# Distance attention: its first norm taken in, one block of keys first, last sums and denominators divided among engines, weights quantised in the last steps

## The chip, the cores and the metric

The kernel runs on one core of a Trainium2 chip. The metric is the device time of one execution in microseconds; a lower time is better. A core has TensorE (PE in the rows; PEld is its loading of weights), VectorE (DVE), ScalarE (ACT), GpSimd (POOL), and SyncE (SP), which here only issues DMAs. The engines run their own instruction lists and wait for each other by semaphores.

## The reference, cut to what matters

A residual stream x of 2048 rows of 128 goes through four layers, each behind a layer norm: distance attention, an FP4 feed forward, causal attention and a Fourier feed forward. The change touches the first norm, the distance attention and the start of the FP4 layer:

```
P = X @ W_in + b_in                      # 16 heads: Q, K, V, G of 64 each
d2 = |q|^2 + |k|^2 - 2 q.k
W = (1e-4 + sqrt(max(d2, 0)))^-2
W = W / (1e-4 + sum(W))
H = G * (W @ V);   x = x + H @ W_out + b_out
# then x = x + fp4_linear(silu(gate) * up), with
# fp4_quant_dequant(w): per 16 numbers, scale = max|w| / 6, nearest point of the FP4 grid
```

## The kernel before

Before the attention there are three blocks, each of which all engines leave together: the loads of x and the constants, `layer_norm` (line 45), which writes the turned rows `xnT`, and `add_row` (line 1834), which adds the output bias to x on VectorE. Then `distance_attention` (line 101) is one block.

It works on heads in pairs. A step `s` is one block of 512 queries of one of 8 pairs, so there are 32 steps; a unit is one tile of 128 keys within it, 16 to a step, 512 in all. The chain of a unit `g` goes over all engines:

- PE `distances` (L418, L419): four matmuls give -d2/2 of 128 keys by 2 x 512 queries in one of two PSUM buffers.
- DVE `clip` (L578): scales and clips it into `weights`, a ring of 24 units.
- ACT: square root of 4 units at a time (L463), after 16 units a change of the function table, and ln and exp of the same 16 units in spans of 4, 4 and 8 (L471, L473), which makes (eps + d)^-2. A batch is 16 units, one step.
- PE `mix` (L434): weights times values into `mixed`, 19 units behind the distances (`LAG`) in PE's own list: distances(g), mix(g - 19), then a piece.
- POOL (L494, L498): the sum over the 16 units of a step, unit by unit, for the denominators.

A unit's place in the ring is free when mix and sum are done with it. Between units, PE and DVE do pieces at fixed places of a step (`pieces_of`, line 197): K and Q, the projections of the next keys and queries, split into a high and a low part on DVE (`keys_high`, `keys_rest`, `queries_high`, `queries_rest`); NK and NQ, their squared norms (`norms` on PE, `rank_four` on DVE); V, values; and, two steps behind, D (denominators, `total`, L364), G (gates), O (output projection) with `denominator`, `invert`, `apply_gate` and `add_out` on DVE. The SP queue moves K and Q parts into the layout of the matmuls; keys go through a store in HBM (`store_k_*`, then `load_k`).

Before its first unit the block does everything of pair 0: all four key blocks with norms and values, then query block 0 (`ahead`, line 191). DVE also quantises the three weight matrices of the FP4 layer there, 30 instructions (`quantise`, line 610) that use ring places 20 to 23. PE, ACT and DVE wait for `primed`, the end of POOL's memsets.

After the last unit, two more rounds of pieces finish steps 30 and 31: PE waits for POOL's last sum, multiplies it by ones, DVE inverts in four reciprocals, gates, PE projects, DVE adds into x. Then `fp4_feed_forward` begins with a block of its own: statistics of all 16 tiles of x on DVE, and the square root on ACT.

## Time and profile before

| | us |
|---|---|
| median of 3 runs | 2852.45 (2850.94 to 2854.27) |
| the profiled execution | 2852.25 |
| its span, first to last instruction | 2850.3 |
| ACT busy in the span | 1895.0 |
| PE busy | 2514.2 |
| DVE busy | 1813.5 |
| POOL busy | 1777.0 |
| granted TensorE clock, mean | 0.924 |

Of the span, 75 us pass before the first distance matmul, the 512 units take until ACT's last exp at 1593.8, and the block ends at 1624.0. The rest (FP4 layer, causal attention, Fourier layer) is touched at its very start only. A busy share is an average over stages; the timeline of one stretch tells which engine is waited for in it.

### The profile page before, as it was taken

To read this page: it belongs to the slowest core of one execution; us is meant where nothing else is said; L and a number is where in the kernel's file an instruction comes from. 1 tells how busy PE (TensorE), PEld (TensorE's weight loads), DVE (VectorE), ACT (ScalarE), POOL (GpSimd) and SP (SyncE) were. 2 spreads that over 40 slices of the span, in tenths; PEclk is the share of its full clock that TensorE was granted. 3 is DMA by queue.
4 is the path that set the end of the run, shared out by engine and by line. 5 is a ranking of instruction groups with operands and counts; after the bars stand their busy time and mean duration, and the time that the engine had idled before them with its cause. 6 is when DMAs were issued, how large, how long until landed. Compare 5 with 4: busy or idle time off the path is not lost. (4 is left out here: it accounts for less than half of the span.)

```text
span 2850.3 us, 29000 instructions
## 1 busy us (share of the span) xinstructions
PE 2514.2 (88%) x10104; PEld 1201.7 (42%) x10104; DVE 1813.5 (64%) x2559; ACT 1895.0 (66%) x1277; POOL 1777.0 (62%) x807
## 2 busy tenths in 40 slices
PE   4789998999998989998988485789999999999997
PEld 2333333334343434343333162345555455555553
DVE  6667676767676767676655374556665655656552
ACT  0699999999999999999999431223433333333343
POOL 0277777777777777777777522245656565655664
PEclk7899999999999999999999676799999999999997
DMA  4212122131221211311200003231222222222200
GB/s 136 59 38 80 36 67 50 40 80 34 51 68 36 72 46 40 80 36 46 57 12 12 8 1 89 56 72 40 56 52 45 63 51 57 51 49 53 49 20 20
DMA packets 87315, 143.02 MB, mean 50 GB/s; under 512 B 15219, under 2 KB 20851, under 8 KB 87171
## 3 DMA queue, kind: packets, MB, share of 16 engines
q1 hardware_dynamic: 87170, 141.17, 20.7%
q8 instruction: 81, 1.33, 0.2%
q14 instruction: 64, 0.52, 0.1%
HBM read 37.68 MB, written 27.28 MB: 23 GB/s over the span
## 5 line engine op out<-in xcount | busy, mean ns | idle before, releaser
L498 POOL TENSOR_TENSOR da_sums<-da_sums,da_weights 128x1024 f32<-128x1024 f32 x448 | 1069.2, 2387 | 171.3 <-ACT da_weights L473 134.4
L578 DVE TENSOR_SCALAR da_weights<-da_scores 128x1024 f32<-128x1024 f32 x512 | 625.3, 1222 | 371.4 <-PE da_scores L419 369.7
L1512 ACT ACTIVATE ca_weights<-ca_scores 128x512 f32<-128x512 f32 (+3 forms) x640 | 309.7, 532 | 621.4 <-PE ca_scores L1470 351.2
L434 PE MATMUL da_mixed<-da_weights,da_values 128*64 128x512 f32 x2048 | 593.6, 662 | 145.2 <-ACT da_weights L473 145.2
L1616 POOL TENSOR_TENSOR ca_sums<-ca_sums,ca_weights 128x1024 f32<-128x1024 f32 (+3 forms) x264 | 520.4, 1971 | 251.1 <-ACT ca_weights L1512 243.5
L418 PE MATMUL da_scores<-da_q_high,da_k_both 128*128 128x512 f32 x1024 | 517.2, 505 | 9.2 <-DMA da_q_low<-da_aux 5.8
L463 ACT ACTIVATE da_weights<-da_weights 128x4096 f32<-128x4096 f32 x128 | 456.4, 3614 | 101.4 <-DVE da_weights L578 101.0
L1667 DVE TENSOR_REDUCE ca_maxima<-ca_found 128x1 f32<-128x512 f32 (+3 forms) x640 | 367.8, 606 | 176.0 <-PE ca_found L1393 101.8
L471 ACT ACTIVATE da_weights<-da_weights,da_eps 128x4096 f32<-128x4096 f32 (+1 forms) x96 | 464.8, 4842 | 0.4
L473 ACT ACTIVATE da_weights<-da_weights 128x4096 f32<-128x4096 f32 (+1 forms) x96 | 457.0, 4760 | 9.1 <-ACT da_weights L471 0.4
L419 PE MATMUL da_scores<-da_q_low,da_k_both 128*128 128x512 f32 x1024 | 417.6, 408 | 0.0
L418 PEld LDWEIGHTS da_scores<-da_q_high,da_k_both 128*128 128x128 f32 x1024 | 200.9, 196 | 334.0 <-issue 274.3
L1485 PE MATMUL ca_mixed<-ca_weights,ca_values 128*64 128x512 f32 (+3 forms) x1280 | 305.7, 556 | 0.0
L1393 PE MATMUL ca_found<-ca_k_both,ca_q_high 128*128 128x512 f32 (+3 forms) x640 | 262.1, 464 | 24.3 <-DMA ca_q_high<-ca_top 19.3
L1468 PE MATMUL ca_scores<-ca_q_high,ca_k_both 128*128 128x512 f32 (+3 forms) x640 | 267.6, 419 | 13.0 <-DMA ca_q_low<-ca_aux 13.0
L434 PEld LDWEIGHTS da_mixed<-da_weights,da_values 128*64 128x64 f32 x2048 | 107.9, 142 | 349.1 <-issue 181.3
L494 POOL TENSOR_TENSOR da_sums<-da_weights 128x1024 f32<-128x1024 f32 x32 | 75.7, 2365 | 269.5 <-issue 172.4
L1470 PE MATMUL ca_scores<-ca_q_low,ca_k_both 128*128 128x512 f32 (+3 forms) x640 | 235.6, 368 | 0.0
L419 PEld LDWEIGHTS da_scores<-da_q_low,da_k_both 128*128 128x128 f32 x1024 | 203.0, 198 | 59.8 <-issue 35.4
L1393 PEld LDWEIGHTS ca_found<-ca_k_both,ca_q_high 128*128 128x128 f32 x640 | 120.3, 197 | 156.9 <-DVE ca_maxima L1667 91.3
L1613 POOL TENSOR_TENSOR ca_sums<-ca_weights 128x1024 f32<-128x1024 f32 x24 | 57.1, 2381 | 189.0 <-ACT ca_weights L1512 183.0
L1366 PE MATMUL ca_side<-xnT,ca_head_w 128*128 128x512 f32 x256 | 138.1, 638 | 21.9 <-DVE ca_rest L1651 9.9
(165 smaller groups left out, 2490.8 us busy)
## 6 DMA issues: line engine op xcount, KB each, us to landing
k_store<-da_top SPq DMA_DIRECT2D x128, 128.0 KB
da_k_both<-k_store SPq DMA_DIRECT2D x32, 512.0 KB
da_q_high<-da_top SPq DMA_DIRECT2D x128, 128.0 KB
ca_k_both<-ca_top SPq DMA_DIRECT2D x128, 128.0 KB, 2.3
ca_q_high<-ca_top SPq DMA_DIRECT2D x128, 128.0 KB, 2.3
k_store<-da_rest SPq DMA_DIRECT2D x64, 128.0 KB
da_q_low<-da_rest SPq DMA_DIRECT2D x64, 128.0 KB
ca_k_both<-ca_rest SPq DMA_DIRECT2D x64, 128.0 KB, 2.3
```

Of the source, the lines that this page charges most:

```text
L418: pe.matmul(out, k_both[:, half, 0, keys], q_high[:, s % 2, half, :], start=True, stop=False)
L419: last = pe.matmul(out, k_both[:, half, 1, keys], q_low[:, s % 2, half, :], start=False, stop=True)
L434: last = pe.matmul(mixed[rows, t % 2, :], values[:, p % 2, c, rows], weights[:, u % RING, half * QB:(half + 1) * QB], start=c == 0, stop=c ...
L463: act.activation(w, w, ACT.Sqrt).then_inc(rooted, PIECE)
L471: act.activation(w, w, ACT.Ln, bias=eps[:, 0:1]).then_inc(logged, 1)
L473: act.activation(w, w, ACT.Exp, scale=-2.0).then_inc(weighed, span)
L498: pool.tensor_tensor(total, total, weights[:, u % RING, :], ALU.add).then_inc(summed, 1)
L578: dve.tensor_scalar(weights[:, g % RING, :], scores[:, g % 2, :], -2.0, 0.0, ALU.mult, ALU.max).then_inc(clipped, 1)
L1393: last = pe.matmul(out[:, 0:many * P], q_high[:, t % SLOTS, h, i * P:(i + 1) * P], k_both[:, p % 2, h, 0, at * P:(at + many) * P], start=T ...
L1512: act.activation(weights[:, g % RING, h, c0:QB], scores[:, k % BANKS, c0:QB], ACT.Exp, scale=SCALE).then_inc(weighed, 1)
L1616: pool.tensor_tensor(total, total, new, ALU.add).then_inc(summed, 1)
L1667: dve.tensor_reduce(maxima[:, t % 2, h, i, at // 4:at // 4 + 1], found[:, n % FINDS, 0:many * P], AX.X, ALU.max).then_inc(found_free, 1)
```

## The change

- The first norm moves into the attention block, one block of 4 tiles at a time (`normalise(b)` on DVE, `flip(b)` on PE, root and copy on ACT). x is loaded in four DMAs, one for each block. Its scratch lies in ring places 14 to 18. The bias row is added by POOL, four instructions during the sums of step 1.
- Before the first unit only key blocks 0 and 1 and query block 0 of pair 0 are made; blocks 2 and 3, their values and the values of blocks 0 and 1 become pieces of step 0. Step 1 gets two key blocks of pair 1 instead of one. Keys of pair 0 go from SBUF straight into `k_both`, without the store in HBM.
- ACT's first batch of 16 becomes batches of 4, 4 and 8.
- The last step: ACT's last span of 8 becomes 4, 2 and 2. POOL sums the first 10 of its 16 units, DVE units 506 to 509, and PE takes the last two units, DVE's sum and POOL's sum together by matmuls with ones. The reciprocal is exp(-ln(.)) on ACT, and the gate is multiplied on DVE beside it.
- The 30 quantising instructions move to units of the last three steps (from unit 9 of step 29); the weights lie in places of `values` that are free by then.
- The statistics of x for the next norm are made in the attention block: of 12 tiles before the last sums, of 4 after the last addition.

The core of the diff:

```diff
-    BATCH = 16
+    BATCHES = (4, 4, 8) + (16,) * (STEPS - 1)
     PIECE = 4
-    SPANS = (4, 4, 8)
+    SPANS = {4: (4,), 8: (4, 4), 16: (4, 4, 8)}
...
+    SCRATCH_FROM = 16
...
+    FP4_LEVEL = 3
+    FP4_STEP = STEPS - 3
+    FP4_BEHIND = (PAIRS - 1) * BLOCKS * UNITS
+    fp4_places = [values[:, 0, 4 * n:4 * n + 4, :].rearrange("p t d -> p (t d)") for n in range(4)]
...
+        return [("K", 0, 0), ("Q", 0), ("NK", 0, 0), ("NQ", 0), ("K", 0, 1), ("NK", 0, 1)]
...
+        if s == STEPS:
+            return {4: ("D", s - 2), 5: ("G", s - 2), 9: ("G", s - 1), 10: ("O", s - 2)}
+        if s == STEPS + 1:
+            return {2: ("D", s - 2), 3: ("O", s - 2)}
+        if s == 0:
+            return {2: ("K", 0, 2), 4: ("NK", 0, 2), 6: ("K", 0, 3), 8: ("NK", 0, 3), 9: ("V", 0, 0), 10: ("Q", 1),
+                    11: ("V", 0, 1), 12: ("V", 0, 2), 13: ("NQ", 1), 14: ("V", 0, 3)}
+        if s == 1:
+            return {0: ("K", 1, 0), 2: ("NK", 1, 0), 5: ("K", 1, 1), 7: ("NK", 1, 1), 9: ("Q", 2), 11: ("NQ", 2),
+                    13: ("V", 1, 0), 14: ("V", 1, 1)}
         p, j = divmod(s, BLOCKS)
-        found = {}
...
+    POOL_UNITS, DVE_UNITS = TOTAL - 6, TOTAL - 2
...
+    def weights_there(u):
+
+        if u >= TOTAL - PIECE:
+            return u + 2 if u % 2 == 0 else None
+        return u + PIECE if u % PIECE == 0 else None
...
+                    if p == 0:
+                        sp.dma_start(k_both[rows, half, kind, cols].bitcast(F32),
+                                     top[rows, :].bitcast(F32)).then_inc(k_loaded[b], 16)
+                    else:
+                        sp.dma_start(k_store[p % 2, rows, half, kind, cols],
+                                     top[rows, :].bitcast(F32)).then_inc(k_stored[b], 16)
...
+        sp.dma_start(identity, constants[0][1]).then_inc(loaded_c, 16)
+        load_x(0)
+        load_w(0)
+        load_x(1)
         sp.dma_start(table[:, :], table_in).then_inc(loaded_t, 16)
-        for p in range(2):
...
+        store_k_top(0, 0)
+        store_k_rest(0, 0)
+        move_q_top(0)
+        move_q_rest(0)
         sp.wait_ge(primed, 1)
-        for b in range(BLOCKS):
+        store_k_aux(0, 0)
+        move_q_aux(0)
+        for b in range(1, BLOCKS):
             store_k_top(0, b)
...
+            if s == FP4_STEP:
+                sp.wait_ge(mixing, FP4_BEHIND)
+                for n, (parts, width) in enumerate(FP4_SHAPES):
+                    sp.dma_start(fp4_places[n][0:parts, 0:width], fp4_in[n]).then_inc(fp4_loaded, 16)
...
+                pe.wait_ge(summed, POOL_UNITS)
+                pe.wait_ge(last_summed, DVE_UNITS - POOL_UNITS - 1)
+                pe.wait_ge(weighed, TOTAL)
+                parts = [sums[:, t % 2, :], last_sum] + [weights[:, u % RING, :] for u in range(DVE_UNITS, TOTAL)]
+            for n, part in enumerate(parts):
+                for half in range(2):
+                    last = pe.matmul(out[half * DH:(half + 1) * DH, :], ones[:, :], part[:, half * QB:(half + 1) * QB],
+                                     start=n == 0, stop=n == len(parts) - 1)
...
+        flip(0)
+        run_piece(("K", 0, 0))
+        run_piece(("Q", 0))
+        flip(1)
+        run_piece(("NK", 0, 0))
+        run_piece(("NQ", 0))
+        run_piece(("K", 0, 1))
+        run_piece(("NK", 0, 1))
...
+                if g in (2, 3):
+                    flip(g)
...
+        act.preload_act_table_set(SQRT_SET)
+        for b in range(BLOCKS):
+            act.wait_ge(have_moments, 4 * b + 4)
+            act.activation(std[:, 4 * b:4 * b + 4], moments[:, 4 * b:4 * b + 4, 1], ACT.Sqrt,
+                           bias=ln_eps).then_inc(have_std, 1)
+            act.wait_ge(have_flipped, 4 * b + 4)
+            act.activation(xnT[:, b * QB:(b + 1) * QB], mixed[:, b % 2, :], ACT.Copy).then_inc(have_xnT, 1)
...
+        for batch in BATCHES:
+            if first:
+                act.preload_act_table_set(SQRT_SET)
...
+            for span in LAST_SPANS if first + batch == TOTAL else SPANS[batch]:
...
+        act.activation(scaled[:, :], side[:, bank, :], ACT.Ln, bias=eps[:, 0:1]).then_inc(last_logged, 1)
+        act.wait_ge(last_logged, 1)
+        act.activation(scaled[:, :], scaled[:, :], ACT.Exp, scale=-1.0).then_inc(last_inverted, 1)
...
+            if t == 1 and c % 4 == 0:
+                add_row(c // 4)
...
+        def normalise(b):
+            dve.wait_ge(loaded_x[b], 16)
+            for t in range(4 * b, 4 * b + 4):
+                dve.bn_stats(stats[:, t, :], x[:, t, :]).then_inc(have_stats, 1)
+            for t in range(4 * b, 4 * b + 4):
+                dve.wait_ge(have_stats, t + 1)
+                dve.bn_aggr(moments[:, t, :], stats[:, t, :]).then_inc(have_moments, 1)
+            dve.wait_ge(have_std, b + 1)
+            dve.reciprocal(rstd[:, 4 * b:4 * b + 4], std[:, 4 * b:4 * b + 4]).then_inc(have_rstd, 1)
+            dve.wait_ge(have_rstd, b + 1)
+            for t in range(4 * b, 4 * b + 4):
+                dve.tensor_scalar(xn[:, t, :], x[:, t, :], moments[:, t, 0:1], rstd[:, t:t + 1],
+                                  ALU.subtract, ALU.mult).then_inc(have_rows, 1)
...
+        def sum_last(u):
+            dve.wait_ge(weighed, DVE_UNITS if u >= TOTAL - PIECE else TOTAL - PIECE)
+            if u == POOL_UNITS + 1:
+                first = weights[:, POOL_UNITS % RING, :]
+            else:
+                dve.wait_ge(last_summed, u - POOL_UNITS - 1)
+                first = last_sum
+            dve.tensor_tensor(last_sum, first, weights[:, u % RING, :], ALU.add).then_inc(last_summed, 1)
...
+        def gate_last():
+            bank, n = bank_of(("G", LAST))
+            dve.wait_ge(side_free[bank], n + 1)
+            dve.wait_ge(mixing, TOTAL)
+            dve.tensor_tensor(full[:, :], full[:, :], mixed[:, LAST % 2, :], ALU.mult).then_inc(last_gated, 1)
+            dve.wait_ge(last_gated, 1)
+            dve.wait_ge(last_inverted, 1)
+            dve.tensor_tensor(scaled[:, :], scaled[:, :], full[:, :], ALU.mult).then_inc(scaled_done, 1)
...
+        normalise(0)
+        normalise(1)
+        dve.wait_ge(loaded_w[0], 16)
+        keys_high(0, 0)
+        keys_rest(0, 0)
         queries_high(0)
         queries_rest(0)
+        dve.wait_ge(loaded_t, 16)
+        rank_four(("NK", 0, 0), add_k, keep_k)
         rank_four(("NQ", 0), add_q, keep_q)
+        keys_high(0, 1)
+        keys_rest(0, 1)
+        normalise(2)
+        rank_four(("NK", 0, 1), add_k, keep_k)
+        normalise(3)
         for s in range(STEPS + 2):
...
+                if s == FP4_STEP and c >= 9 or FP4_STEP < s < STEPS and c not in (4, 10, 12, 14):
+                    quantise_some(1)
...
+        stats_of(range(12))
+        bias_last()
+        for u in range(POOL_UNITS + 1, DVE_UNITS):
+            sum_last(u)
+        gate_last()
+        add_out(LAST)
+        stats_of(range(12, 16))
...
-        for t in range(TILES):
-            dve.bn_stats(stats[:, t, :], x[:, t, :]).then_inc(have_stats, 1)
-        for t in range(TILES):
-            dve.wait_ge(have_stats, t + 1)
-            dve.bn_aggr(moments[:, t, :], stats[:, t, :]).then_inc(have_moments, 1)
```

ACT's list at its start. Before, one batch of sixteen units stands ahead of the first table change back:

```order
L463 ACTIVATE da_weights<-da_weights 128x4096 [waits da_clipped] x4
L464 ACT_TABLE_LOAD
L471 ACTIVATE da_weights<-da_weights,da_eps 128x4096 [waits da_rooted]
L473 ACTIVATE da_weights<-da_weights 128x4096 [waits da_logged]
L471 ACTIVATE da_weights<-da_weights,da_eps 128x8192 [waits da_rooted]
L473 ACTIVATE da_weights<-da_weights 128x8192 [waits da_logged]
L459 ACT_TABLE_LOAD
```

Now the batch is four units, and the norm's roots and copies stand ahead of it:

```order
L592 ACTIVATE xnT<-da_mixed 128x512 [waits da_have_flipped]
L601 ACTIVATE da_weights<-da_weights 128x4096 [waits da_clipped,da_primed]
L602 ACT_TABLE_LOAD
L608 ACTIVATE da_weights<-da_weights,da_eps 128x4096 [waits da_rooted]
L610 ACTIVATE da_weights<-da_weights 128x4096 [waits da_logged]
L597 ACT_TABLE_LOAD
L601 ACTIVATE da_weights<-da_weights 128x4096 [waits da_clipped]
```

The first exp stands behind four units and not behind sixteen (the block of 4 is there twice, then one of 8).

DVE's list ahead of the first clip (the last line of each piece). Before, the end of key block 3, its values and query block 0:

```order
L560 SCALAR_TENSOR_TENSOR da_aux<-da_square,da_table,da_side 128x512
L648 TENSOR_TENSOR da_weights<-da_weights,da_fp_scale 128x352
L568 TENSOR_TENSOR da_values<-da_side,da_head_w 128x512
L540 TENSOR_SCALAR da_full<-da_side,da_head_w 128x512
L541 TENSOR_SCALAR da_top<-da_side,da_head_w 128x512
L546 SCALAR_TENSOR_TENSOR da_square<-da_side,da_head_w,da_full 128x512
L549 SCALAR_TENSOR_TENSOR da_rest<-da_side,da_head_w,da_top 128x512
L558 TENSOR_SCALAR da_square<-da_side,da_table 128x512
L578 TENSOR_SCALAR da_weights<-da_scores 128x1024
```

Now the end of key block 1 with the norms of x blocks 2 and 3 around it:

```order
L707 SCALAR_TENSOR_TENSOR da_rest<-da_side,da_head_w,da_top 128x512
L667 BN_STATS da_weights<-x 128x6 x4
L670 BN_AGGR da_weights<-da_weights 128x2 x4
L672 RECIPROCAL da_weights<-da_weights 128x4
L675 TENSOR_SCALAR da_weights<-x,da_weights 128x128 x4
L735 TENSOR_SCALAR da_square<-da_side,da_table 128x512
L737 SCALAR_TENSOR_TENSOR da_aux<-da_square,da_table,da_side 128x512
L754 TENSOR_SCALAR da_weights<-da_scores 128x1024 x3
L698 TENSOR_SCALAR da_full<-da_side,da_head_w 128x512
```

Two key blocks, all values and the quantising are gone from ahead of the first clip, and the norm has come in.

DVE's list at the end of the attention. Before:

```order
L586 TENSOR_SCALAR da_scaled<-da_side 128x512
L593 RECIPROCAL da_scaled<-da_scaled 128x128 x4
L598 TENSOR_TENSOR da_scaled<-da_mixed,da_scaled 128x512
L601 SCALAR_TENSOR_TENSOR da_scaled<-da_side,da_head_o,da_scaled 128x512
L608 TENSOR_TENSOR x<-x,da_side 128x512
L1842 UNCONDITIONAL_BRANCH
```

Now, for the last step:

```order
L809 BN_STATS da_weights<-x 128x6 x12
L812 BN_AGGR moments<-da_weights 128x2 x12
L792 TENSOR_SCALAR da_full<-da_side,da_head_o 128x512
L787 TENSOR_TENSOR da_weights<-da_weights 128x1024 x3
L799 TENSOR_TENSOR da_full<-da_full,da_mixed 128x512
L802 TENSOR_TENSOR da_scaled<-da_scaled,da_full 128x512
L820 TENSOR_TENSOR x<-x,da_side 128x512
L809 BN_STATS da_weights<-x 128x6 x4
L812 BN_AGGR moments<-da_weights 128x2 x4
```

Three sums and 12 tiles of statistics have come ahead of the last gate, and the four reciprocals have left DVE.

## Rows read from the trace of the kernel before

**Rows 1.** Stretches: busy us (instructions) of each engine, granted clock, DMA.
```profile
core 0: us, PE busy (x) PEld busy (x) DVE busy (x) ACT busy (x) POOL busy (x), PEclk, DMA share, GB/s
187.00:1549.00 1362.00, 1248.20 (x4548) 534.61 (x4546) 965.08 (x1045) 1318.90 (x350) 1038.90 (x436) 0.94 0.21 50
```

**Rows 2.** ACT's waits in 187:1549: in total, times, longest.
```profile
ACT da_weights L463 <- DVE da_weights L578: 33.1, 28, 1.9
```

**Rows 3.** Timeline of ACT: start, us, instruction, [idle before <- releaser].
```profile
85.72 3.62 ACT L463 ACTIVATE da_weights<-da_weights 128x4096 f32<-128x4096 f32 x1 [56.89 <-DVE da_weights L578]
112.53 3.71 ACT L471 ACTIVATE da_weights<-da_weights,da_eps 128x4096 f32<-128x4096 f32 x1
116.34 3.62 ACT L473 ACTIVATE da_weights<-da_weights 128x4096 f32<-128x4096 f32 x1
...
141.45 1.28 ACT L459 ACT_TABLE_LOAD   x1
...
187.11 1.28 ACT L459 ACT_TABLE_LOAD   x1
...
1586.79 7.03 ACT L473 ACTIVATE da_weights<-da_weights 128x8192 f32<-128x8192 f32 x1
```

**Rows 4.** Timeline, the first norm and the first projection.
```profile
8.70 3.19 DVE L68 BATCH_NORM_STATS2 ln_stats<-x 128x6 f32<-128x128 f32 x16
13.62 4.19 DVE L76 TENSOR_SCALAR ln_xn<-x,ln_moments,ln_rstd 128x128 f32<-128x128 f32 x16
15.30 0.60 ACT L86 ACTIVATE xnT<-ln_flipped 128x512 f32<-128x512 f32 x1 [2.00 <-PE ln_flipped L96]
27.58 2.08 PE L346 MATMUL da_side<-xnT,da_head_w 128*128 128x512 f32 x2 [9.24 <-POOL da_eps L484]
```

**Rows 5.** DMA issues in 0:80: KB each, median us from issue to landing.
```profile
x<-in_x SPq DMA_DIRECT2D x1, 0.5 KB, 6.4
```

**Rows 6.** Timeline, query block 0 and the first distances (SPq: the time of issuing).
```profile
67.02 2.63 SPq L274 DMA_DIRECT2D da_q_high<-da_top  x4
70.12 0.75 DVE L560 SCALAR_TENSOR_TENSOR da_aux<-da_square,da_table,da_side 128x512 fp32r<-128x512 f32 x1
75.07 0.80 PE L418 MATMUL da_scores<-da_q_high,da_k_both 128*128 128x512 f32 x1 [5.78 <-DMA da_q_low<-da_aux]
77.19 1.22 DVE L578 TENSOR_SCALAR da_weights<-da_scores 128x1024 f32<-128x1024 f32 x1 [6.32 <-PE da_scores L419]
```

**Rows 7.** Timeline, clips and mixes of step 1.
```profile
124.03 1.23 DVE L578 TENSOR_SCALAR da_weights<-da_scores 128x1024 f32<-128x1024 f32 x1 [6.88 <-PE da_scores L419]
...
143.61 1.08 PE L434 MATMUL da_mixed<-da_weights,da_values 128*64 128x512 f32 x4
145.75 1.08 PE L434 MATMUL da_mixed<-da_weights,da_values 128*64 128x512 f32 x4
...
151.01 1.23 DVE L578 TENSOR_SCALAR da_weights<-da_scores 128x1024 f32<-128x1024 f32 x1 [1.80 <-PE da_scores L419]
```

**Rows 8.** Timeline, the end of the attention and the start of the FP4 layer.
```profile
1593.89 19.36 POOL L498 TENSOR_TENSOR da_sums<-da_sums,da_weights 128x1024 f32<-128x1024 f32 x8 [4.33 <-ACT da_weights L473]
1601.25 4.51 PE L434 MATMUL da_mixed<-da_weights,da_values 128*64 128x512 f32 x20
1613.40 1.97 PE L364 MATMUL da_side<-da_sums,da_ones 128*64 128x512 f32 x4 [7.64 <-POOL da_sums L498]
1623.34 0.69 DVE L608 TENSOR_TENSOR x<-x,da_side 128x512 f32<-128x512 f32 x1 [2.23 <-PE da_side L373]
1624.38 3.19 DVE L870 BATCH_NORM_STATS2 ff_stats<-x 128x6 f32<-128x128 f32 x16
1629.31 4.19 DVE L878 TENSOR_SCALAR ff_xn<-x,ff_moments,ff_rstd 128x128 f32<-128x128 f32 x16
```

**Rows 9.** Timeline: a sum of two SBUF tensors on DVE; quantising.
```profile
19.28 2.29 DVE L1840 TENSOR_TENSOR x<-x,bias_rows 128x2048 f32<-128x2048 f32 x1 [1.47 <-PEq L63]
50.76 0.69 DVE L646 TENSOR_TENSOR da_weights<-da_weights,da_fp_offset 88x512 f32<-88x512 f32 x1
```

More of the change, by code:

```diff
@@ L356, in norms @@
         def norms(piece, sel, square):
+            pe.wait_ge(loaded_t, 16)
             out, full = claim(piece)
-            pe.matmul(out, sel, square[:, :], start=True, stop=True).then_inc(full, 1)
+            pe.matmul(out, sel, square, start=True, stop=True).then_inc(full, 1)
         def total(piece, t):
             out, full = claim(piece)
-            pe.wait_ge(summed, (t + 1) * UNITS)
-            for half in range(2):
-                last = pe.matmul(out[half * DH:(half + 1) * DH, :], ones[:, :],
-                                 sums[:, t % 2, half * QB:(half + 1) * QB], start=True, stop=True)
+            if t < LAST:
+                pe.wait_ge(summed, (t + 1) * UNITS)
+                parts = [sums[:, t % 2, :]]
+            else:
+                pe.wait_ge(summed, POOL_UNITS)
[6 more added lines that the diff above has]
+                                     start=n == 0, stop=n == len(parts) - 1)
             last.then_inc(full, 1)
```

329 lines of the change are left out of this document (195 added, 134 removed).

## The prediction

> **What bounds the kernel now.** The stretches first: in the steady part of the attention ACT is busy 1318.9 of 1362 us (97%) and PE 1248.2 (92%, with modelled ends), DVE 71% and POOL 76% [rows 1]. ACT's waits there are all of one kind, for a clip, 33.1 us in 28 times [rows 2], and these clips wait for distances. So ACT sets the pace, with PE close behind it. The timeline of ACT shows what lies outside that pace: the first square root starts at 85.72, the first batch ends at 141.45, the second at 187.11, the last exp ends at 1586.79 + 7.03 = 1593.82 [rows 3], and the FP4 block starts at 1624.38 [rows 8]. The steps in the middle keep their lists on all engines, so the change is a matter of three stretches: until the second batch is done, after the last exp, and the statistics of the FP4 block.
>
> **The start.** Before, the first clip starts at 77.19 [rows 6]. What must now precede it on DVE: four norms of 4 tiles, two key blocks and one query block, three norms of rank four. One norm is a quarter of 3.19 + 4.19 us [rows 4] with 0.3 of aggregation and about 0.6 for root and reciprocal (13.62 - 8.70 - 3.19 = 1.73 for sixteen, mostly latency), 2.7; four are 11. Projection work goes at 0.66 a piece of 512, 2.7 for four (four times the 0.74 of [rows 6], overlapping by a tenth), 8.1 for three; the rank-four pairs are 1.45 each, 4.4. Sum 23.5. It can start when the first quarter of x is there: the whole took 6.4 us from its issue [rows 5]; bounds are 3.5 (a quarter of the bytes, some fixed time) and 7.2 on the span's clock; I take 4.5. Waits inside it: xnT is there 2.3 us after its first normalised row (15.30 + 0.60 - 13.62, [rows 4]), then a cold projection of 2.08 [rows 4] of which normalise(1) hides most; the key block 1 must wait until the auxiliary rows of block 0 are moved, and SP issues them behind four top moves for K and four for Q (2.63 us [rows 6]): aux issued near 20, landed near 22, so 2 us of wait; the norm of NQ and the root of block 3, which stands on ACT behind a copy that waits for flip(2) on PE, 3 more. So the first clip stands at about 33.
>
> Step 0 then is 16 clips at 1.14 pitch, two key blocks, one query block and four values: 18.2 + 12.3 + 2.4 = 33 us of DVE, and 7 of waits for landed moves and PE, so unit 15 is clipped near 73. ACT: first batch of 4 after clip 3, near 42, and 3.62 + 1.28 + 3.71 + 3.62 = 12.3 [rows 3], done 54.5; second 68; third of 8, whose last root waits for clip 15, near 93. Before this point was 141.45 [rows 3]. If ACT were alone, batch two would end 45.7 later, at 138.3, and the gain would be the full 187.11 - 138.3 = 48.8.
>
> But it isn't alone. With mixes in PE's list a unit without pieces takes 145.75 - 143.61 = 2.14 us [rows 7]. From clip 20 to clip 31 before took 151.01 - 124.03 = 27.0 us with Q, NQ and one V among its pieces [rows 7]. The new step 1 has a second K, NK and a second V there, about 1.1 each: 30.3, with one more unit 32.4, from unit 19 on, which I put at 82 (step 0 ends 73, its query moves are there at 75, three units with a key block, 7 us). Clip 31 then ends near 116 and not at the 104.6 at which ACT would want its last root. Batch two ends at 117 + 3.6 + 1.3 + 29.0 = 151. **Gain 187 - 151 = 36**, bounds 28 (all waits a few us longer) and 48.8. Afterwards both engines stand to each other as before, so this gain is kept.
>
> POOL's four additions of the bias row stand in step 1, 4 x about 1.4 us (the DVE row for four times the size is 2.29 [rows 9]; POOL's own sums take 19.36 / 8 = 2.42 for 1024 columns [rows 8]); POOL is idle a quarter of a step [rows 1], and only its idle time pays: 0. SP's queue has 12 loads ahead of the first move, all issued before its data exist: 0. Leaving out the store in HBM for pair 0 is within the walk.
>
> **The middle.** The 30 quantising instructions (16 us in all, the wide ones 0.69 [rows 9]) now stand one by one behind clips of the last three steps, in which no key blocks are made. DVE has 29% free [rows 1], but just after a batch ends clips and distances alternate without slack (2.14 a unit [rows 7]) and each 0.69 can delay a distance. I take 2 us in all; bounds 0 and 7. If ACT finds slack there, nothing.
>
> **The end.** Let E be the last exp. The last span of 8 becomes 4 + 2 + 2: a span of 2 costs, by the slope (7.03 - 3.62)/4 = 0.85 a unit under the 3.62 [rows 3], 1.9 for exp and 2.0 for ln, so 7.3 + 7.8 against 14.2: E is 0.9 later. Before, from E: 8 sums of POOL, 19.4; D 2.0; bias, four reciprocals, gate; O; the addition; the block ends, 30.5 us in all (1624.38 - 1593.82). Now POOL's last units 496 to 505 become ready from E - 22 on, 10 x 2.42 = 24 less one, ready at about E. DVE's three sums (2.29 for 2048 columns, so 1.15 each [rows 9]; upper bound POOL's 2.42) stand behind the output of step 30 and 3.3 us of statistics and end at about E. From E: mixes of units 510 and 511, 8 passes, and D, 16 passes, at 4.51/20 = 0.225 a pass [rows 8]: 1.9 + 3.7. Ln and exp of 512 columns, 0.7 + 0.6, near the 0.60 of the copy [rows 4] (bounds 0.6 and a quarter of 3.71 each); one product 0.7; O 1.2; addition 0.69 [rows 8]; four tiles of statistics 1.1; the block's end 0.35. With some 0.1 at each handover, 11.5. Tail 0.9 + 11.5 = 12.4 against 30.5; I take **17.5** saved.
>
> The bound of this from above is PE's clock. D before ran at 1.97 for 4 passes [rows 8], 0.49 each, after 7.64 us of idleness: the lower of the two levels (1.2 GHz), against 0.225 at the higher (2.4). Now PE works from E - 22 on with gaps of about 2 us. At the lower level the 24 passes cost 24 x 0.27 = 6.3 more.
>
> The Trainium skill (TensorE: Matmul & The Clock Gate, What's actually happening) says that the throttled level is the default and activity releases it. That speaks for a warm PE only if these gaps are too short to drop it; by the page both outcomes are possible, and the sum would be 2798 or 2804.
>
> **The FP4 block.** It loses 16 statistics and aggregations; its normalised rows start 4.93 us after the first statistic (1629.31 - 1624.38 [rows 8]); now after a table load 1.28 [rows 3], root, reciprocal and handovers, 1.95. **3.0** saved, bounds 2 and 3.5; the next in the chain is DVE itself, so it is not hidden. The weights' load is issued in the same place and needed later.
>
> **Sum**, against the profiled execution of 2852.25 (0.2 under the median of the runs): 2852.25 - 36 + 2 - 17.5 - 3 = 2797.75.
>
> **Rivals.**
> - A. ACT alone sets the start: PE keeps up in step 1, the gain there is 48.8. For it: DVE's own work in step 1 is only 32 us. Against it: the pace of 2.14. 2852.25 - 48.8 + 2 - 17.5 - 3 = 2785.
>
> A rule of the Trainium skill (ScalarE: Activation LUTs, What ACT_TABLE_LOAD costs) puts a switch at 2.66 us, 1.28 of load and 1.38 of draining. Four switches more would make this rival 2790 by it. The trace disagrees: the second batch's 187.11 - 141.45 = 45.66 us [rows 3] hold four roots (about 14.2) and 29.0 of ln and exp, so its two switches take 2.5 together.
>
> - B. PE is at the lower level at the end: 2798 + 6 = 2804.
> - C. The moves of keys and queries are late in steps 0 and 1: distances 8, 12 and 16 wait for moves whose last part is issued only after DVE's rank-four pair; four waits of 2 to 3 us more, gain at the start 26: 2808. For it: the wait of 5.78 for da_q_low before the first distance [rows 6].
> - D. Slower: PE becomes the bound of the middle. PE is 8% free in it; if the moved start or the direct moves put its pieces where its clock falls each step, ACT waits more. It decides at 55.5 / 29 = 1.9 us more per step; at 2.5, 29 x 2.5 = 73 and 2852 + 17 = 2870. Against it: the lists of steps 2 to 28 are the same.
> - E. The early start is given back: the ring, POOL or the later quantising stall ACT until the total is within 0.2% (5.7 us) of before. Nothing in the rows supports it but PE's 92%.
>
> **How the numbers follow.** Forecast 0.50, A 0.12, B 0.20, C 0.13, D 0.02, E 0.03. The likeliest is 2798. The range, 2784 to 2811, takes in A, B and C, and the unknown prices (x's landing 2.7 us, quantising 7, the tail 6); it leaves out D, E and sums of several bad bounds. 0.2% is about what a measurement of this kernel tells from no change. Faster by more: 0.95; within: 0.03; slower: 0.02.
>
> **What would show it.** In the profile after: first clip near 33 (right if 30 to 37); first square root of the attention near 42; the second batch's last root waiting for a clip, batch end near 151, and if it ends near 138 rival A holds; D at the end in about 3.7 us (7.8 is rival B); from the last exp to the FP4 block 11.5 us; normalised rows 2 us into it; ACT's waits between batches still 0.7 to 1.9 us, more only in the last three. The prediction is wrong if ACT's waits in the middle grow, or if the last sums of DVE or POOL end later than the last mixes.

## The result, and the profile after

The changed kernel takes 2807.53 us (median of 4 runs, 2804.94 to 2809.45) against 2852.11 us before: a ratio of 0.9842, 95% interval 0.9825 to 0.9859. The forecast was 2798, with a range of 2784 to 2811. The profiled execution took 2807.46 us, its span is 2805.4 and the granted clock 0.934 of full speed (0.924 before). The span is 44.9 us shorter than before. Cut at five marks of ACT's timeline, it divides so (a full batch is sixteen units, so the second one is that of step 1; after the change the first stands as 4, 4 and 8):

| stretch | before, us | after, us | difference | forecast |
|---|---|---|---|---|
| start to the end of the second full batch | 187.11 | 153.03 | -34.1 | -36 |
| from there to the start of the last batch | 1361.09 | 1373.14 | +12.05 | +2 |
| last batch, to the last exp | 45.62 | 46.64 | +1.0 | +0.9 |
| last exp to the FP4 block | 30.50 | 12.64 | -17.9 | -19.0 (with the +0.9 18.1, taken as 17.5) |
| FP4 block to the layer norm behind it | 87.38 | 82.28 | -5.1 | -3 |
| the rest | 1138.60 | 1137.67 | -0.9 | 0 |

One row is off by much, the middle. First the start, on ACT's timeline (start, busy us, instruction, idle before it and its releaser), against [rows 3]:

```profile
40.80 3.62 ACT L601 ACTIVATE da_weights<-da_weights 128x4096 f32<-128x4096 f32 x1 [2.15 <-DVE da_weights L754]
53.17 1.28 ACT L597 ACT_TABLE_LOAD   x1
66.85 1.28 ACT L597 ACT_TABLE_LOAD   x1
75.31 3.62 ACT L601 ACTIVATE da_weights<-da_weights 128x4096 f32<-128x4096 f32 x1 [3.54 <-DVE da_weights L754]
95.01 1.28 ACT L597 ACT_TABLE_LOAD   x1
106.96 3.62 ACT L601 ACTIVATE da_weights<-da_weights 128x4096 f32<-128x4096 f32 x1 [3.52 <-DVE da_weights L754]
119.17 3.62 ACT L601 ACTIVATE da_weights<-da_weights 128x4096 f32<-128x4096 f32 x1 [8.60 <-DVE da_weights L754]
153.03 1.28 ACT L597 ACT_TABLE_LOAD   x1
```

The last root of the second full batch (the one at 119.17) waits 8.60 us for a clip. ACT alone is therefore not the limit there. On DVE's timeline the same stretch shows x landed at 4.27, the first clip at 32.10, and clip 31 at 117.86; DVE waited for PE just before it:

```profile
4.27 0.87 DVE L667 BATCH_NORM_STATS2 da_weights<-x 128x6 f32<-128x128 f32 x4 [3.41 <-DMA x<-in_x]
32.10 2.35 DVE L754 TENSOR_SCALAR da_weights<-da_scores 128x1024 f32<-128x1024 f32 x2
69.45 1.22 DVE L754 TENSOR_SCALAR da_weights<-da_scores 128x1024 f32<-128x1024 f32 x1 [3.07 <-PE da_scores L543]
78.82 1.23 DVE L754 TENSOR_SCALAR da_weights<-da_scores 128x1024 f32<-128x1024 f32 x1 [3.01 <-PE da_scores L543]
117.86 1.23 DVE L754 TENSOR_SCALAR da_weights<-da_scores 128x1024 f32<-128x1024 f32 x1 [1.20 <-PE da_scores L543]
```

In the middle, the whole stretch and ACT's waits in it (line, waited for, us in total, times, longest) answer to [rows 1] and [rows 2]: 45.1 us in 29 waits instead of 33.1 in 28, and the longest is 5.5 instead of 1.9.

```profile
153.00:1526.00 1373.00, 1254.11 (x4544) 535.98 (x4542) 986.90 (x1072) 1317.94 (x349) 1042.70 (x437) 0.94 0.20 50
```

```profile
ACT da_weights L601 <- DVE da_weights L754: 45.1, 29, 5.5
```

The two long waits are in the batches of steps 29 and 30 (51.28 and 49.58 us, before 45.66 and 46.59; these two differences are 8.6 of the middle's 12.05 us):

```profile
1442.74 3.63 ACT L601 ACTIVATE da_weights<-da_weights 128x4096 f32<-128x4096 f32 x1 [5.49 <-DVE da_weights L754]
1492.32 3.62 ACT L601 ACTIVATE da_weights<-da_weights 128x4096 f32<-128x4096 f32 x1 [3.80 <-DVE da_weights L754]
```

What DVE did ahead of the first of these waits and right behind it, and POOL beside it (its eight sums of that stretch, then one of them):

```profile
1422.04 0.67 DVE L843 TENSOR_REDUCE da_fp_peak<-da_values 88x32 f32<-88x512 f32 x1
1426.00 1.77 DVE L845 TENSOR_SCALAR da_fp_scale<-da_fp_peak 88x32 f32<-88x32 f32 x1
1428.83 1.43 DVE L847 TENSOR_SCALAR da_fp_peak<-da_fp_peak 88x32 f32<-88x32 f32 x1
1432.11 0.33 DVE L849 RECIPROCAL da_fp_inverse<-da_fp_peak 88x32 f32<-88x32 f32 x1
1438.02 2.90 DVE L853 SCALAR_TENSOR_TENSOR da_fp_offset<-da_values 88x512 bf16<-88x512 f32 x1
1441.44 1.21 DVE L754 TENSOR_SCALAR da_weights<-da_scores 128x1024 f32<-128x1024 f32 x1
1444.36 1.81 DVE L857 TENSOR_TENSOR da_values<-da_values,da_fp_offset 88x512 f32<-88x512 f32 x1
1447.23 0.67 DVE L859 TENSOR_TENSOR da_values<-da_values,da_fp_offset 88x512 f32<-88x512 f32 x1
```

```profile
1425.37 20.26 POOL L652 TENSOR_TENSOR da_sums<-da_sums,da_weights 128x1024 f32<-128x1024 f32 x8 [4.17 <-ACT da_weights L610]
1437.99 2.37 POOL L652 TENSOR_TENSOR da_sums<-da_sums,da_weights 128x1024 f32<-128x1024 f32 x1
```

POOL's eight sums end at 1445.63. Until then a scaling of 88x32 numbers takes 1.77 or 1.43 us and L853 2.90; L853 starts 0.03 us behind the start of a sum of POOL (1437.99) and ends 0.56 us behind its end. The clip at 1441.44, for which ACT's root at 1442.74 waits, stands behind it in DVE's list. The reciprocal keeps its 0.33 beside POOL, and behind POOL's end L859 takes 0.67. (The reduction at 1422.04 ran before POOL's eight sums began and says nothing of this; quant_reduce below does.) In the trace of the kernel before, the same 30 instructions ran with POOL idle; summed over their groups they take 14.2 us there and 31.2 after.

The tail, from the last sums to the FP4 block, against [rows 8]:

```profile
1552.98 20.50 POOL L652 TENSOR_TENSOR da_sums<-da_sums,da_weights 128x1024 f32<-128x1024 f32 x8
1568.28 3.00 DVE L787 TENSOR_TENSOR da_weights<-da_weights 128x1024 f32<-128x1024 f32 x1
1571.38 3.19 DVE L787 TENSOR_TENSOR da_weights<-da_weights 128x1024 f32<-128x1024 f32 x1
1574.67 1.23 DVE L787 TENSOR_TENSOR da_weights<-da_weights 128x1024 f32<-128x1024 f32 x1
1570.90 1.91 ACT L610 ACTIVATE da_weights<-da_weights 128x2048 f32<-128x2048 f32 x1
1573.77 1.03 PE L558 MATMUL da_mixed<-da_weights,da_values 128*64 128x512 f32 x4
1576.16 1.08 PE L486 MATMUL da_side<-da_sums,da_ones 128*64 128x512 f32 x4 [1.35 <-DVE da_weights L787]
1577.04 2.77 PE L486 MATMUL da_side<-da_weights,da_ones 128*64 128x512 f32 x12
1581.30 0.69 DVE L802 TENSOR_TENSOR da_scaled<-da_scaled,da_full 128x512 f32<-128x512 f32 x1 [4.80 <-ACT da_scaled L617]
1585.45 1.28 ACT L1155 ACT_TABLE_LOAD   x1 [4.26 <-PEq L2045]
1587.38 1.88 DVE L1102 TENSOR_SCALAR ff_xn<-x,moments,ff_rstd 128x128 f32<-128x128 f32 x7
```

DVE's three sums take 7.62 us together, 2.54 on average, but they are not alike: the two that start while POOL sums take 3.00 and 3.19 us, and the third, behind POOL's end at 1573.48, takes 1.23. The first pass of D, the denominators, waits 1.35 us for the last of them, behind mixes that are done at 1574.8. D's sixteen passes are at 0.23 us each: PE runs at the higher of its two clock levels. The normalised rows start 1.93 us into the FP4 block.

### The profile page after: what moved, and what is told of

It is laid out like the page before. It is cut to its first block and busy times, and to the rows that moved or that the text cites. A ratio compares the mean times of both kernels' runs of the same rounds, so it can differ in the third digit from the quotient of the medians.

```text
span 2805.4 us, 29034 instructions
## 1 busy us (share of the span) xinstructions
PE 2507.9 (89%) x10116; PEld 1197.7 (43%) x10116; DVE 1828.7 (65%) x2560; ACT 1902.6 (68%) x1291; POOL 1771.8 (63%) x805
## 3 DMA queue, kind: packets, MB, share of 16 engines
q8 instruction: 81, 1.33, 0.2%
## 5 line engine op out<-in xcount | busy, mean ns | idle before, releaser
L652 POOL TENSOR_TENSOR da_sums<-da_sums,da_weights 128x1024 f32<-128x1024 f32 x442 | 1058.5, 2395 | 174.4 <-ACT da_weights L610 138.2
L608 ACT ACTIVATE da_weights<-da_weights,da_eps 128x4096 f32<-128x4096 f32 (+2 forms) x99 | 465.7, 4704 | 0.4
L610 ACT ACTIVATE da_weights<-da_weights 128x4096 f32<-128x4096 f32 (+2 forms) x99 | 457.6, 4622 | 9.4 <-ACT da_weights L608 0.4
```

The lines of the kernel that those rows point to most:

```text
L608: act.activation(w, w, ACT.Ln, bias=eps[:, 0:1]).then_inc(logged, 1)
L610: act.activation(w, w, ACT.Exp, scale=-2.0).then_inc(weighed, span)
L652: pool.tensor_tensor(total, total, weights[:, u % RING, :], ALU.add).then_inc(summed, 1)
```

## The experiments

The theory after this reading, called the lock theory below: DVE instructions of certain kinds wait while a sum of POOL runs, so quantising beside POOL's sums costs the middle some 9 us, and the same stretches the first two of the three last sums. The rivals are that the plain amount of added DVE work does it, or the loads of the weights. For the start the question is what its end depends on. Twelve kernels were run; each gives the median of four runs, and the stages are from its one profiled execution (0 is the changed kernel; "29, 30": the batches of steps 29 and 30; "tail": last exp to FP4 block).

| kernel | time | ratio to before, 95% | batch two ends | 29, 30 | tail |
|---|---|---|---|---|---|
| 0 | 2807.53 | 0.9842 (0.9825 to 0.9859) | 153.03 | 51.28, 49.58 | 12.64 |
| no_quant | 2798.57 | 0.9819 (0.9804 to 0.9834) | 153.08 | 45.70, 46.43 | 12.83 |
| quant_reduce | 2800.65 | 0.9826 (0.9810 to 0.9843) | 153.25 | 45.78, 47.11 | 12.74 |
| quant_late | 2816.00 | 0.9879 (0.9864 to 0.9893) | 151.86 | 45.70, 46.54 | 29.50 |
| quant_split | 2803.93 | 0.9836 (0.9821 to 0.9851) | 153.91 | 46.82, 45.67 | 16.77 |
| quant_gaps | 2798.76 | 0.9819 (0.9804 to 0.9833) | 153.18 | 46.72, 45.67 | 13.18 |
| keys_first | 2808.01 | 0.9846 (0.9831 to 0.9860) | 153.46 | 51.26, 49.55 | 12.61 |
| one_batch | 2808.13 | 0.9846 (0.9832 to 0.9861) | 155.85 | 48.85, 49.54 | 13.48 |
| step1_light | 2804.79 | 0.9834 (0.9818 to 0.9851) | 150.55 | 51.24, 49.56 | 12.63 |
| sums_504 | 2806.98 | 0.9845 (0.9830 to 0.9859) | 152.00 | 48.83, 49.49 | 11.84 |
| sums_512 | 2815.88 | 0.9879 (0.9863 to 0.9896) | 153.14 | 49.63, 47.99 | 23.13 |
| tail_order | 2798.07 | 0.9816 (0.9801 to 0.9831) | 153.01 | 48.87, 47.98 | 9.64 |
| best | 2790.17 | 0.9791 (0.9776 to 0.9805) | 151.09 | 45.67, 46.50 | 10.36 |

The kernel before ran again beside each of the twelve, and took 2850.16 to 2851.12 us there instead of 2852.11. A difference of two times in this table is therefore up to 2 us too favourable to the later kernel; by the ratios no_quant and quant_gaps are 6.6 us under the changed kernel, tail_order 7.4 and best 14.5, and sums_512 is 10.5 over it. Only the interval of best lies wholly under that of the changed kernel. What a cause cost is therefore read from the stages.

### Is it the quantising, and is it its plain work?

no_quant leaves the 30 instructions out and stores the weights as they were loaded:

```
-        sp.wait_ge(fp4_chain, FP4_PARTS * len(FP4_SHAPES))
+        sp.wait_ge(fp4_loaded, 48)
...
-                if s == FP4_STEP and c >= 9 or FP4_STEP < s < STEPS and c not in (4, 10, 12, 14):
-                    quantise_some(1)
```

> The 30 quantising instructions are left out (the weights are stored as loaded); their loads and stores stay. Lock theory (the batches of steps 29 and 30 are long because DVE instructions that read two SBUF tensors wait while POOL sums): both batches fall from 51.3 and 49.6 us to 46.5 to 47.7, the time from 2807.5 to about 2799. Rival, the loads of the weights or the order of steps 28 to 31 stretch them: both stay near 50 us and the time at 2807.

quant_reduce leaves the quantising out too, and puts reductions in place of its ten kinds of instruction:

```
+            used = width if part in (0, 4, 5, 6, 7, 8, 9) else 96
+            done = dve.tensor_reduce(peak[:, 0:used // FP4_BLOCK], blocks_of(flat[:, 0:used]), AX.X, ALU.max,
+                                     apply_absolute_value=True)
```

> Each of the 30 quantising instructions is replaced, at the same place, by a TENSOR_REDUCE that reads one SBUF tensor and lasts about as long as it lasts alone (0.67 us for 88x512, 0.2 for the small ones), some 15 us in all; the stored weights are then not quantised. Lock theory: none of them is stretched, batches 29 and 30 take 46.5 to 48.5 us, the time is 2799 to 2801. Rival, the plain work of 15 us more on DVE is what its slack cannot hold: the batches stay at 50 and 51 us, the time at 2806 to 2808.

Without the instructions, 2798.57 us, and the two batches take 92.1 us together instead of 100.9; with 15.1 us of reductions in their places, 2800.65, and the two batches take 45.78 and 47.11. So the loads are not the cause, and the amount of work explains at most 0.8 us of the two batches. This reduction of quant_reduce stands where the changed kernel had 2.90 for L853; it runs beside POOL's sums, which last from 1425.57 to 1445.29:

```profile
1439.21 0.67 DVE L843 TENSOR_REDUCE da_fp_peak<-da_values 88x32 f32<-88x512 f32 x1
```

```profile
1425.57 19.72 POOL L652 TENSOR_TENSOR da_sums<-da_sums,da_weights 128x1024 f32<-128x1024 f32 x8 [4.15 <-ACT da_weights L610]
```

### Where can the quantising stand?

quant_late, and quant_split beside it:

```
+                if s == STEPS and c == 0:
+                    quantise_some(30)
```
```
+                if s == LAST and c not in (4, 10, 12, 14):
+                    quantise_some(1)
+                if s == STEPS and c == 0:
+                    quantise_some(30)
```

> All 30 quantising instructions come after the last clip, where DVE waited 17.3 us for the sums of the last step but one. Both theories: batches 29 and 30 back to 46.5 to 47.7, 8.6 us less. Lock theory: POOL sums until 1546 and again from 1550.5, so the 16 us become 20 to 24, the denominators of the last step but one start up to 5 us late and the end of the tail with them: 2799 to 2804. Rival (no lock, 16 us fit into 17.3): nothing is late, 2799.

> 12 of the 30 quantising instructions stand in step 31, whose batch did not grow, 18 after the last clip; none in steps 29 and 30. Lock theory: 18 instructions cost 10 to 14 us of the 17.3 in which DVE waited, nothing in the tail is late, 8.6 us less: about 2799. Rival (step 31 has no room for the first twelve): its batch grows by 2 to 4 us, 2801 to 2803.

Both gave the middle back and lost at the end, quant_late far beyond what was expected: its tail is 29.5 us. The size was wrong: 20 to 24 us were expected for the thirty, and they took 37.9. In a row beside POOL's sums, most of the held ones take about as long as a whole sum of POOL, 2.3 to 2.9 us. DVE's timeline in quant_late, while POOL sums again:

```profile
1546.36 2.34 DVE L855 TENSOR_SCALAR da_fp_offset<-da_fp_offset 88x512 bf16<-88x512 bf16 x1
1548.73 2.89 DVE L857 TENSOR_TENSOR da_values<-da_values,da_fp_offset 88x512 f32<-88x512 f32 x1
1551.66 2.73 DVE L859 TENSOR_TENSOR da_values<-da_values,da_fp_offset 88x512 f32<-88x512 f32 x1
1554.42 2.72 DVE L861 TENSOR_TENSOR da_values<-da_values,da_fp_scale 88x512 f32<-88x512 f32 x1
1557.18 0.52 DVE L843 TENSOR_REDUCE da_fp_peak<-da_values 128x22 f32<-128x352 f32 x1
...
1566.70 0.68 DVE L762 TENSOR_SCALAR da_scaled<-da_side 128x512 f32<-128x512 f32 x1
```

The denominators of step 30 (L762) start 50.4 us behind the start of the last batch, in the changed kernel 29.1, and everything of the tail queues behind them on DVE. In quant_split twelve instructions stood in step 31, whose batch took 46.83 us all the same (46.64 in the changed kernel), but eighteen late ones still delayed the tail by 4 us: no gain in time that its interval can tell (0.9836 against 0.9842).

quant_gaps puts them where POOL stands idle, which is right behind the fourth clip of a step; DVE waits there too.

```
+                if FP4_STEP <= s < STEPS and c == 3 or s == STEPS and c == 0:
+                    quantise_some(8)
```

> The quantising instructions come in four groups (8, 8, 8, 6), behind the fourth clip of steps 29, 30 and 31 and behind the last clip, where POOL stands idle for 4.6 to 5.3 us and DVE waits 8 us. Lock theory: each takes its time alone (0.18 to 0.69 us, 3.5 to 4.2 a group), batches 29 to 31 are as without quantising (45.7 to 46.6), the tail is not late: 2798 to 2800. Rival (POOL's idle stretch moves or the loads of the weights are not there at step 29): a group runs into POOL's next sums, some 4 us, 2802 to 2804.

Measured 2798.76, as without quantising. DVE and POOL of quant_gaps in step 30:

```profile
1445.31 0.68 DVE L859 TENSOR_TENSOR da_values<-da_values,da_fp_offset 88x512 f32<-88x512 f32 x1
1447.46 0.18 DVE L845 TENSOR_SCALAR da_fp_scale<-da_fp_peak 88x32 f32<-88x32 f32 x1
1448.98 0.69 DVE L853 SCALAR_TENSOR_TENSOR da_fp_offset<-da_values 88x512 bf16<-88x512 f32 x1
1453.38 1.22 DVE L754 TENSOR_SCALAR da_weights<-da_scores 128x1024 f32<-128x1024 f32 x1 [3.71 <-PE da_scores L543]
```

```profile
1434.08 9.79 POOL L652 TENSOR_TENSOR da_sums<-da_sums,da_weights 128x1024 f32<-128x1024 f32 x4
1449.44 2.46 POOL L648 TENSOR_TENSOR da_sums<-da_weights 128x1024 f32<-128x1024 f32 x1 [5.56 <-issue]
```

L845 is back at 0.18 and L853 at 0.69, between POOL's end at 1443.87 and its next start at 1449.44, and the clip behind them still waits 3.71 us for PE. Not all was alone: the first group waited 1.46 us for its weights and its last two took 2.34 and 2.81, and the thirty sum to 25.3 us. Where DVE waited anyway they cost next to nothing: batches 29 and 30 take 92.4 us together, and 92.1 without the instructions.

### The sums of the tail

```
-    POOL_UNITS, DVE_UNITS = TOTAL - 6, TOTAL - 2
+    POOL_UNITS, DVE_UNITS = TOTAL - 8, TOTAL - 2
```

> POOL stops two units earlier (504 sums instead of 506) and DVE sums five units instead of three. Lock theory: POOL is done near 1568.4, when DVE's first sum starts, and the five sums take 1.2 to 1.3 us each instead of 2.54: they end near 1574.6 instead of 1575.9, D starts behind the last mixes at 1574.8 to 1575, 1.2 us earlier: 2806. Rival, 2.54 us is what a sum of two SBUF tensors of 128x1024 costs DVE: the five end at 1581, 5 us late, 2812 to 2813.

```profile
1567.02 6.53 DVE L787 TENSOR_TENSOR da_weights<-da_weights 128x1024 f32<-128x1024 f32 x5
```

Five sums in 6.53 us, one every 1.33 and each 1.22 or 1.23 long, with POOL done at 1566.17: the tail is 0.8 us shorter though DVE sums two units more. That is the lock again, on the unchanged instruction and in the opposite direction. In time it can't be told from the changed kernel (2806.98).

sums_512 undoes the division (beside this line, PE's D takes POOL's sums alone again):

```
-    POOL_UNITS, DVE_UNITS = TOTAL - 6, TOTAL - 2
+    POOL_UNITS, DVE_UNITS = TOTAL, TOTAL
```

> All sums of the last step are POOL's again, DVE and PE take none (the rest of the tail stays). POOL ends unit 505 at 1573.5 at 2.56 us each; six more at 2.42 end at 1588.0, D's four passes at 1589.1 instead of 1579.8, the feed-forward block starts 9.3 us later: 2816 to 2817. Rival, POOL without DVE's sums beside it runs faster (2.42 instead of 2.56) from unit 498 on: one us less, 2815.

POOL's last 14 sums take 34.28 us, 2.45 each, the tail is 10.5 us longer and the time 8.4 by the medians, 10.5 by the ratios: dividing the last sums is worth more than half of the tail's gain.

tail_order changes which of D's parts stands where on PE (with POOL to unit 503, DVE 504 to 507):

```
+                if u in (TOTAL - 4, TOTAL - 2):
+                    total_last((u - TOTAL + 4) // 2 * 2)
                 if 0 <= u < TOTAL:
                     mix(u)
+                if u == TOTAL - 3:
+                    total_last(1)
```

> Quantising as in the changed kernel; in the tail POOL sums to unit 503, DVE 504 to 507, and PE adds D's parts in the order in which they are ready (POOL's sums, units 508 and 509, DVE's sums, 510 and 511), the last before the last two mixes. Theory (D's 16 passes behind the mixes and DVE's sums are the chain): last exp to ACT's Ln of D 2.0 us instead of 7.0, the mixes then end 3.9 behind the last exp, last exp to feed-forward block 8.8 to 9.2 instead of 12.6: 2803.5 to 2804. Rival, DVE's last sum is the end of the chain: 3 us saved becomes 1, 2806.

The tail fell to 9.64 us, near the 8.8 to 9.2 expected. On ACT's timeline the logarithm of D follows 2.98 us behind the last exp (1565.49 + 1.91), not 7.04:

```profile
1565.49 1.91 ACT L631 ACTIVATE da_weights<-da_weights 128x2048 f32<-128x2048 f32 x1
1570.38 0.69 ACT L636 ACTIVATE da_scaled<-da_side,da_eps 128x512 f32<-128x512 f32 x1 [2.98 <-PE da_side L500]
1577.04 1.28 ACT L1176 ACT_TABLE_LOAD   x1 [5.32 <-PEq L2066]
```

The time fell by 9.5 us by the medians and 7.4 by the ratios, more than the 3.7 expected. Of the span's 11.6, 3.0 are the tail's and 5.4 the middle's, 4.0 of them in batches 29 and 30 (48.87 and 47.98 with the same quantising in the same places; the last section says where the first of these differences lies), and 3.2 lie behind the start of the FP4 block, for which no cause was found. So only the tail's 3.0 us are shown to be the edit's. They hold two things together: the new order of D's parts, and POOL's two units less, which took 0.8 us off the tail by itself in sums_504.

### The start

keys_first:

```
-            return {2: ("K", 0, 2), 4: ("NK", 0, 2), 6: ("K", 0, 3), 8: ("NK", 0, 3), 9: ("V", 0, 0), 10: ("Q", 1),
+            return {9: ("V", 0, 0), 10: ("Q", 1),
...
+        for b in (2, 3):
+            flip(b)
+            run_piece(("K", 0, b))
+            run_piece(("NK", 0, b))
         pe.wait_ge(primed, 1)
```

> The keys of all four blocks are projected before the first distances, instead of one block (and the second under way); all else stays. If the first block's lead is worth what it moves the first clip: first clip 15 us later (47 instead of 32.1), batch two ends 15 later, 2820 to 2823. PE-bound theory (the lead work taken out of step 0 lets its clips come faster, and clip 31 decides): first clip at 47, clip 15 at 82 to 85 instead of 75, batch two ends 6 to 12 us later, 2813 to 2819. Rival, ACT's later work hides it: 2807.

All three estimates of the end were wrong except the rival's, and not for the rival's reason. The first clip came 14.3 us later, as expected, but unit 15 was clipped at 74.47 + 1.22 = 75.69; in the changed kernel it is done when the root at 75.31 starts:

```profile
46.42 2.36 DVE L757 TENSOR_SCALAR da_weights<-da_scores 128x1024 f32<-128x1024 f32 x2
...
74.47 1.22 DVE L757 TENSOR_SCALAR da_weights<-da_scores 128x1024 f32<-128x1024 f32 x1
```

What DVE and PE have to do up to unit 15 is the same in either order; that this sum sets the end of step 0 is the explanation that fits, argued and not tested further. Clip 31 then starts at 118.30 instead of 117.86. That one block goes first starts ACT 10.6 us earlier and is worth 0.4 us at the end of batch two.

one_batch:

```
-    BATCHES = (4, 4, 8) + (16,) * (STEPS - 1)
+    BATCHES = (16,) * STEPS
```

> The first 16 units are one batch again instead of 4, 4 and 8; two pairs of table loads fewer. PE-bound theory: batch two's last root waits for clip 31 in either, and with one batch the exps of units 8 to 15 end at 109.3, the mixes behind them release clip 31 at 119: batch two ends at 153 to 154, the time is 2807 to 2808.5. Rival, the early small batches set the pace of all that follows: batch two ends 5 to 7 us later, 2812.5 to 2814.5.

Batch two ends 2.8 us later, between the two theories; the time can't be told from the changed kernel's. Splitting the first batch is worth at most 3 us.

step1_light:

```
-                    13: ("V", 1, 0), 14: ("V", 1, 1)}
+                    }
...
+        if s in (2, 3):
+            found[12] = ("V", 1, s - 2)
```

> Two value projections of the second pair (V of blocks 0 and 1) move from step 1 to steps 2 and 3. PE-bound theory: their eight passes of PE in front of clip 31 go, the last root of batch two starts 1.5 to 2.5 us earlier, steps 2 and 3 have room: 2805 to 2806. Rival, DVE or the transfers of the query's low part set clip 31: under 0.5 us, 2807 to 2808.

Batch two ends 2.5 us earlier, at the top of what was expected, so the list of step 1 does set clip 31. That it is PE's part of it and not DVE's (a value projection costs DVE 0.68 us as well) is read from the trace of the changed kernel, where DVE waits 1.20 us for PE right before this clip. But the last batch starts only 0.7 us earlier: the middle gave 1.8 back. The time, 2804.79, can't be told from 2807.53.

### All three together

best has the edits of quant_gaps, tail_order and step1_light.

> The three edits together: quantising where POOL stands idle (8 us less), the tail's new order (3.7 less), two value projections moved from step 1 to steps 2 and 3 (0.7 to 2.5 less). If they add up: 2793 to 2795.5. If the middle gives one of them back, as it gave back 1.8 of the 2.5 us of the projections: 2796 to 2798.

Measured 2790.17 us, 0.9791 of before (0.9776 to 0.9805), and the fastest kernel of this study: 17.4 us under the changed one by the medians and 14.5 by the ratios, where the sum of the three was expected to be 12 to 14.5. Its batches of steps 29 and 30 take 45.67 and 46.50, its middle 1362.82 in place of 1373.14, and the tail 10.36.

## Why the prediction was right, and the terms that were off

The direction, the stages and which engine decides in each were right, except in the middle's last steps; the time came out 9.5 us above the forecast and inside the range. It stands nearest to the 2808 of rival C, and what C describes did not happen, so the time alone confirms no mechanism. Against the forecast the start took 1.9 us more, the middle 10.0 and the last batch with the tail 0.6; the FP4 block took 2.1 less and the rest 0.9. Without these 3.0 us, which were not forecast, the time would have been about 2810.5, at the edge of the range: that it lies well inside is in part luck. By its steps:

- **The start** was right: -34.1 for -36. x landed at 4.27 (4.5 forecast), first clip 32.10 (33), first root 40.80 (42), batches done at 53.17, 66.85 and 95.01 (54.5, 68, 93), clip 31 starting at 117.86 (ended near 116), batch two at 153.03 (151). Rival A (ACT alone, batch end 138) is out: the last root waited 8.60 us, and step1_light showed that PE's list sets it. Rival C is out as well; the waits it named are there (3.07 before 69.45, 3.01 before 78.82, for distances whose query parts were late), but they were in the walk. The sentence "this gain is kept" holds only in the main: the batches of steps 2 to 4, right behind the new start, take 143.2 us instead of 140.6, and step1_light's extra 2.5 us were kept to a third. What the walk hid is that its early milestones decide nothing: keys_first moved them by 7 to 14 us and the end by 0.4.
- **The middle** was mis-sized: the term "I take 2 us in all; bounds 0 and 7" measured +12.05. Of it 8.6 is the batches of steps 29 and 30, shown by no_quant and quant_reduce, which give 8.7 and 8.0 us of the two batches back. The wrong step is "16 us in all, the wide ones 0.69 [rows 9]": that row was taken with POOL idle, and the same thirty instructions (14.2 us there, not 16) took 31.2 us in the last three steps, many of them beside POOL's sums. The other 3.4 us lie in the batches of steps 2 to 28, 47.12 us on average instead of 46.99, in every variant (47.06 to 47.20). ACT's waits there run in the same steps of 0.7, 1.6, 1.7 and 1.9 us as before (the first is 2.1), with the long ones more often; in no_quant they sum to 36.6 us, in the kernel before to 33.1. Why, stays open.
- **The tail** was right in sum (12.64 for 11.5, and +1.0 for +0.9), but its term for DVE's three sums was not: 1.15 us each was taken, with 2.42 as the upper bound. That price holds for the third (1.23) and for all five of sums_504; the two beside POOL took 3.00 and 3.19, over the bound. The cost was 0.8 to 1.4 us, since the mixes end near the same time.
- **Rival B** is out: D's 16 passes took 3.65 us (3.7 forecast), at the higher level, after gaps of 1.96 and 1.35 us; before, at the lower level, the gap was 7.64 [rows 8].
- **The FP4 block** gave 5.1 for 3: the rows start 1.93 us into it (1.95 forecast), which is the 3.0; the other 2.1 come later in it, and they are luck: with the same instructions this block took 81.7 to 82.7 us in eight of the thirteen kernels of the table (82.28 in the changed one) and 84.1 to 84.6 in the other five, and 84.4 is what the forecast's 3.0 gives. What decides between the two stays open.
- **POOL's additions, SP's queue, the store in HBM left out**: put at nothing. No wait of ACT or DVE in the start names POOL or the store. DVE waits 3.68 us for the moved keys of block 0 (2 in the walk), and PE 3.21 us for queries; whether SP's twelve loads have a share in that is not shown.
- **Sums**: three slips, none of which moves the forecast much: 93 + 45.7 is 138.7 and not 138.3, so rival A's gain is 48.4; the gains that rival D must undo sum to 56.5 less the 2 of the middle, not 55.5; and 18.1 became 17.5 without a reason (16.9 was measured).
- **Rivals D and E**: D did not come, PE is no bound of the middle. E's "later quantising stalls ACT" is what happened, at a sixth of the size that E needed.

The last sentence of the forecast named two things that would make it wrong, and both occurred: ACT's waits grew from 33.1 to 45.1 us, and DVE's last sum ended at 1575.90, 1.1 us behind the last mixes. By its own test the forecast's account of the middle was wrong, though its number stood; the first of the two is 10.0 us of the miss, the second about 1.

## What to carry to other kernels

Work that is moved is to be priced by what runs beside it in its new place: the row of an instruction holds for the neighbours that it had. Before DVE work on SBUF tensors is put behind others, look at POOL's timeline for the stretch in which it stands idle; here that stretch came once a step, DVE waited in it too, and the same thirty instructions cost next to nothing there (0.3 us of two batches) and 8.7 us elsewhere. An early first result is worth only what the last unit of the ramp gains by it: sum the work up to that unit; here the sum was the same in either order, and the end moved by 0.4 us.
